# Two groups projected inside the attention units, gelus over pairs of banks, results as one float32 product

### What does this kernel compute?

```python
t = x + conv(_ln_c(x))             # attention over 4096 positions, then a 384 x 384 projection and a batch norm
# in conv: xm = relu(concatenate([softmax(q k) v, x_skip])); y = bn(w_proj @ xm)
t = _to_tokens(t)                  # one row of 384 channels per position
h = gelu(_ln_t(t) @ kron(c_fc_1, c_fc_2).T)     # c_fc_1 is 1536 x 32, c_fc_2 is 1 x 12
out = t + h @ kron(c_proj_1, c_proj_2).T        # c_proj_1 is 32 x 1536, c_proj_2 is 12 x 1
```

### What does the change do?

Group 1 is transposed, projected and made residual (three of its four tiles) within the last group's units too, eight products a unit in place of six. Groups 2 and 3 are projected between the ups of groups 0 and 1. Two banks hold projected tiles in place of three; the gelu works on two pairs of banks, 1024 columns at once, in place of three single banks. GpSimd makes group 0's results alone, once the last group's features are split; groups 1 to 3 go by the float32 product, and two buffers `zs` hold the gathered downs.

```diff
...
-PRODUCTS_AHEAD = (6, 6, 6, 0)
-PRODUCTS_AT = [5] * 6 + [2] * 2 + [5, 5, 4, 3] + [2] * 6 + [3] * 6 + [3] * 3
-assert sum(PRODUCTS_AHEAD) + sum(PRODUCTS_AT) == (NG - 1) * TPC * TERMS
-DOWN_AFTER, Z_COPY_AFTER, Z_TURN_AFTER, LAST_TURN_AT = 6, 15, 19, (8, 10, 11)
-EARLY_TURNS = {4: (0, 0, 5), 5: (0, 1, 4), 6: (0, 2, 5), 11: (1, 0, 6), 12: (1, 1, 6), 13: (1, 2, 6)}
-EARLY_PRODUCTS, PRODUCTS_FROM = 6, 7
-EARLY_OUT = (9, 10, 12, 13)
-NORMALISE_AT, SPLIT_AT = 14, 15
+PAIRS = JT // 2
+PRODUCTS_AHEAD = (6, 6, 0, 0)
+PRODUCTS_AT = [5] * PAIRS + [5] * PAIRS
+assert sum(PRODUCTS_AHEAD) + sum(PRODUCTS_AT) == 2 * TPC * TERMS
+DOWN_AFTER, Z_COPY_AFTER, Z_TURN_AT, LAST_TURN_AT = 3, 8, 14, (2, 3, 4)
+EARLY_TURNS = {4: ((0, 0, 5),), 5: ((0, 1, 4), (1, 0, 7)), 6: ((0, 2, 5), (1, 1, 7)), 7: ((1, 2, 7),)}
+TURN_NO = {(0, 0): 0, (0, 1): 1, (1, 0): 2, (0, 2): 3, (1, 1): 4, (1, 2): 5}
+TURN_AFTER = {(0, 2): (0, 0), (1, 1): (1, 0), (1, 2): (1, 1)}
+THIRD_TURN_AT = NU - 2
+EARLY_PRODUCTS, PRODUCTS_FROM = 8, 7
+EARLY_OUT = {9: (0, 0), 10: (0, 1), 11: (0, 2), 12: (0, 3), 13: (1, 0), 14: (1, 1), 15: (1, 2)}
+NORMALISE_AT, SPLIT_AT = 12, 14
...
-UP_BANKS = (0, 1, 2)
-Z_BANK = 3
-TILE_BANKS = (4, 5, 6)
+TURN_BANKS = (0, 1, 2)
+UP_BANKS = (0, 2)
+Z_BANK = 6
+TILE_BANKS = (4, 5)
...
-RESULTS_POOL = 2
+RESULTS_POOL = 1
...
-def tile_bank(q, t):
-    return TILE_BANKS[t % 2] if q == 0 else TILE_BANKS[((q - 1) * TPC + t) % len(TILE_BANKS)]
-def result_bank(q, t):
-    return TILE_BANKS[((NG - 1 + q - RESULTS_POOL) * TPC + t) % len(TILE_BANKS)]
+def tile_bank(t):
+    return TILE_BANKS[t % len(TILE_BANKS)]
+def turn_no(q, k):
+    return TURN_NO[q, k] if q < 2 else q * KT + k
 def u_bank(q):
...
               for half_kb in (wide[:, TPC * C:2 * TPC * C], fc_raw[:, :])]
-        zs = wide[:, 3072:3584]
+        zs = [wide[:, 3072:3584], wide[:, 3584:4096]]
...
-            for q in range(NG - 1):
+            for q in (1, 0, 2):
...
+                        if g == NG - 1:
+                            pe.wait_ge(xt_copied, len(TURN_NO))
                 for h in range(KPU):
...
-                if g == NG - 1 and i in EARLY_TURNS:
-                    turn_input(*EARLY_TURNS[i])
+                if g == NG - 1:
+                    for turn in EARLY_TURNS.get(i, ()):
+                        turn_input(*turn)
...
-                if n == UNITS - 1:
+                if (g, i) == (NG - 1, THIRD_TURN_AT):
...
                     for k in range(KT):
-                        turn_input(2, k, UP_BANKS[k])
+                        turn_input(2, k, TURN_BANKS[k])
...
-                if q == 0 and k == 2:
-                    pe.wait_ge(xt_copied, 1)
-                if q == 1 and k == 0:
-                    pe.wait_ge(half_kept, NG)
-                if q == 1 or q == NG - 1:
+                if (q, k) == (1, 0):
+                    pe.wait_ge(rows_copied, SEGS)
+                if (q, k) in TURN_AFTER:
+                    pe.wait_ge(xt_copied, TURN_NO[TURN_AFTER[q, k]] + 1)
+                if q == NG - 1:
...
                 for part, src in ((0, xm_hi), (1, xm_lo)):
...
                 for t in range(TPC):
-                    bk = ps[:, tile_bank(q, t), 0:C]
+                    bk = ps[:, tile_bank(t), 0:C]
                     for n, (part, k, w) in enumerate(terms):
...
-                            pe.wait_ge(xt_copied, (q + 1) * KT)
+                            pe.wait_ge(xt_copied, turn_no(q, KT - 1) + 1)
...
-                            if q == 0 and t >= 2 or q == 1 and t < 2:
-                                pe.wait_ge(x1_ready, q * TPC + t - 1)
-                            elif (q, t) > (1, 2):
+                            if (q, t) > (0, 1):
...
             def turn_u(q):
...
+                if q == 0:
+                    pe.wait_ge(half_kept, NG)
...
+                if q == NG - 1:
+                    pe.wait_ge(zt_copied, 1)
                 for t in range(TPC):
...
             def up(q, j):
-                n = q * JT + j
+                n = q * PAIRS + j
...
-                if n < len(UP_BANKS):
-                    pe.wait_ge(xt_copied, 2 * KT + n + 1)
-                pe.wait_ge(g_ready, n + 1)
-                mm(ps[:, UP_BANKS[n % len(UP_BANKS)], :], fc1[:, j * P:(j + 1) * P], uc[:, q % 2, :], start=True, stop=True
-                   ).then_inc(h_ready, 1)
+                if n == 0:
+                    pe.wait_ge(xt_copied, 2 * KT + 2)
+                elif n == 1:
+                    pe.wait_ge(xt_copied, 3 * KT)
+                else:
+                    pe.wait_ge(g_ready, n - 1)
+                for h in range(2):
+                    last = mm(ps[:, UP_BANKS[n % 2] + h, :], fc1[:, (2 * j + h) * P:(2 * j + h + 1) * P], uc[:, q % 2, :],
+                              start=True, stop=True)
+                last.then_inc(h_ready, 1)
             def down(q, r):
-                pe.wait_ge(g_ready, q * JT + 4 * r + 4 + len(UP_BANKS))
+                pe.wait_ge(g_ready, q * PAIRS + 2 * r + 2)
...
                 for c in range(4):
...
+            def result(q, t):
+                n = (q - RESULTS_POOL) * TPC + t
+                pe.wait_ge(z_copied, q + 1)
+                if n == 0:
+                    pe.wait_ge(p2_ready, 1)
+                if n < len(TILE_BANKS):
+                    pe.wait_ge(x1_ready, NG * TPC + n + 1 - len(TILE_BANKS))
+                else:
+                    pe.wait_ge(out_dve, n + 1 - len(TILE_BANKS))
+                mm(ps[:, tile_bank(t), 0:C], zs[q % 2][:, t * P:(t + 1) * P], p2_parts[:, :], start=True, stop=True
+                   ).then_inc(result_ready, 1)
             def turn_z(q):
...
-                if q >= RESULTS_POOL:
-                    if q == RESULTS_POOL:
-                        pe.wait_ge(p2_ready, 1)
-                    for t in range(TPC):
-                        n = NG * TPC + (q - RESULTS_POOL) * TPC + t
-                        if n - len(TILE_BANKS) < NG * TPC:
-                            pe.wait_ge(x1_ready, n + 1 - len(TILE_BANKS))
-                        else:
-                            pe.wait_ge(out_dve, n + 1 - len(TILE_BANKS) - NG * TPC)
-                        last = mm(ps[:, result_bank(q, t), 0:C], zs[:, t * P:(t + 1) * P], p2_parts[:, :], start=True, stop=True)
-                        last.then_inc(result_ready, 1)
-                    return
-                if q >= 1:
-                    pe.wait_ge(zt_copied, q)
                 for t in range(TPC):
-                    last = mm(ps[:, TURN_BANK, Z_AT + t * DR:Z_AT + (t + 1) * DR], zs[:, t * P:(t + 1) * P], sum_parts[:, :],
-                              start=True, stop=True)
+                    last = mm(ps[:, TURN_BANK, Z_AT + t * DR:Z_AT + (t + 1) * DR], zs[q % 2][:, t * P:(t + 1) * P],
+                              sum_parts[:, :], start=True, stop=True)
...
             def phase_c():
-                products = chain(*(project(q) for q in range(1, NG)))
-                for n in range(NG * JT + Z_TURN_AFTER - JT + 1):
-                    q, j = divmod(n, JT)
+                products = chain(project(2), project(3))
+                results = [(q, t) for q in range(RESULTS_POOL, NG - 1) for t in range(TPC)]
+                for n in range(NG * PAIRS + DOWN_AFTER - 1):
+                    q, j = divmod(n, PAIRS)
...
+                        if q == NG - 1:
+                            result(*results.pop(0))
+                            result(*results.pop(0))
...
                         for _ in range(PRODUCTS_AHEAD[q]):
...
                         for _ in range(PRODUCTS_AT[n]):
...
-                    done, step = divmod(n - DOWN_AFTER, 4)
+                    done, step = divmod(n - DOWN_AFTER, 2)
...
-                    if n >= Z_TURN_AFTER and (n - Z_TURN_AFTER) % JT == 0:
-                        turn_z((n - Z_TURN_AFTER) // JT)
+                    if n == Z_TURN_AT:
+                        turn_z(0)
+                    if n >= (NG - 1) * PAIRS and results:
+                        result(*results.pop(0))
+                assert not results
+                for t in range(TPC):
+                    result(NG - 1, t)
             def first_maxima(c, first, count):
                 for t in range(first, first + count):
...
             def phase_b():
-                products = project(0)
+                products = chain(project(0), project(1))
                 for n in range(UNITS):
...
                 for dst, src in qkv_loads:
...
-            act.sem_inc(g_ready, len(UP_BANKS))
             def copy_weights():
...
             def gelu(q, j):
-                n = q * JT + j
+                n = q * PAIRS + j
...
-                if q >= 1 and j % 4 == 0:
-                    act.wait_ge(down_done, (q - 1) * (JT // 4) + j // 4 + 1)
-                act.activation(gel[:, j, :], ps[:, UP_BANKS[n % len(UP_BANKS)], :], ACT.Gelu, scale=gelu_scale[:, 0:1]).then_inc(g_ready, 1)
+                if q >= 1 and j % 2 == 0:
```

(68 more changed lines are left out.)

### Where does the old version spend its time?

The page is one execution under the profiler, slowest core; times in us unless marked ns, Lnnn a source line. Parts: engine busy times, 40 slices in busy tenths (PEclk is TensorE's granted clock), DMA queues, the critical chain, the costliest instruction groups (busy, mean ns, idle before and its releaser), DMA issues.

```text
span 283.2 us, 5898 instructions; the slowest of 8 cores (279.4 to 283.2 us)
## 1 busy us (share of the span) xinstructions
PE 240.9 (85%) x2230; PEld 166.5 (59%) x2230; DVE 206.8 (73%) x543; ACT 189.7 (67%) x297; POOL 167.8 (59%) x137
## 2 busy tenths in 40 slices
PE   0247877998979899999999996997999998996884
PEld 0145653786746777677777774785688544432232
DVE  0796969976747788788887889774258897999133
ACT  2028662676388789989899995787755675757460
POOL 0058653594047878887898879596966010475600
PEclk9999985599998999999999999898899999999599
DMA  2999984000000000000000000706064200012223
GB/s 55 291 289 288 305 194 59 1 1 2 0 2 0 2 0 5 2 2 0 2 2 0 2 2 0 115 17 98 2 113 69 42 2 0 3 37 76 98 103 135
DMA packets 13820, 17.13 MB, mean 60 GB/s; under 512 B 3456, under 2 KB 12928, under 8 KB 13792
## 3 DMA queue, kind: packets, MB, share of 16 engines
q1 hardware_dynamic: 11392, 13.54, 17.4%
q0 software_dynamic: 2112, 3.15, 6.9%
q10 hardware_dynamic: 288, 0.07, 0.1%
HBM read 10.46 MB, written 3.15 MB: 48 GB/s over the span
## 4 chain that ended last, share of the span: by engine, by line
PE 62%; DVE 13%; issue 8%; ACT 7%; POOL 6%; DMA 2%; SPq 0%; DVEq 0%; ACTq 0%; POOLq 0%
PE ps L597 8%; PE ps L544 7%; PE ps L704 7%; PE ps L632 5%; PE ps L630 5%; PE ps L627 5%; PE ps L634 5%; PE ps L581 4%; PE ps L738 3%; PE ps L729 3%; DVE mxp L1235 2%; DMA ln<-in_ln 2%; ACT vq L879 2%; PE ps L754 2%; PE ps L553 2%
## 5 line engine op out<-in xcount | busy, mean ns | idle before, releaser
L1571 POOL TENSOR_TENSOR pool<-pool 128x1024 f16<-128x1024 f32 x45 | 97.4, 2171 | 37.5 <-ACT pool L954 37.2
L1230 DVE TENSOR_REDUCE mxp<-ps 128x1 f32<-128x512 f32 x96 | 64.5, 689 | 17.2 <-PE ps L544 15.5
L950 ACT ACTIVATE pool<-ps 128x1024 f16<-128x1024 f32 x45 | 46.2, 1027 | 19.2 <-PE ps L597 19.0
L954 ACT ACTIVATE pool<-ps 128x1024 f32<-128x1024 f32 x56 | 56.8, 1028 | 1.7 <-PE ps L597 1.7
L630 PE MATMUL ps<-vs,pool 128*128 128x97 f16 x360 | 53.5, 210 | 0.0
L632 PE MATMUL ps<-vs,pool 128*128 128x96 f16 x360 | 53.4, 211 | 0.0
L634 PE MATMUL ps<-vs,pool 128*128 128x97 f16 x360 | 53.4, 210 | 0.0
L992 ACT ACTIVATE pool<-ps,gelu_scale 128x512 f32<-128x512 f32 x48 | 31.0, 691 | 20.7 <-PE ps L729 20.6
L632 PEld LDWEIGHTS ps<-vs,pool 128*128 128x128 f16 x360 | 35.9, 100 | 7.5 <-issue 1.4
L544 PE MATMUL ps<-ks,qs 96*128 96x512 bf16 x96 | 37.5, 396 | 2.9 <-DVE mxp L1230 2.5
L630 PEld LDWEIGHTS ps<-vs,pool 128*128 128x128 f16 x360 | 35.7, 99 | 5.3 <-issue 0.8
(11 more groups left out here) (178 smaller groups left out, 462.7 us busy)
## 6 DMA issues: line engine op xcount, KB each, us to landing
xtok<-in_xtok SPq DMA_DIRECT2D x7, 768.0 KB, 14.2
xtok<-shift_row POOLq DMA_DIRECT2D x4, 768.0 KB, 6.8
out<-xtok SPq DMA_DIRECT2D x3, 768.0 KB, 3.6
wide<-in_x SPq DMA_DIRECT2D x8, 192.0 KB, 12.4
xtok<-in_xtok SPq DMA_DIRECT2D x4, 192.0 KB, 7.0
out<-xtok SPq DMA_DIRECT2D x4, 192.0 KB, 1.9
wp_raw<-in_w_proj_t SPq DMA_DIRECT2D x1, 576.0 KB, 8.3
fc_raw<-in_fc_t SPq DMA_DIRECT2D x3, 192.0 KB, 8.6
```

The source lines that it names most:

```text
L950: act.activation(p_hi[:, i % RING, :].rearrange("p (h n) -> p h n", h=KPU), scores, ACT.Exp, scale=SCALE).then_inc(high_act, 1)
L954: act.activation(p32[:, i % RING, :].rearrange("p (h n) -> p h n", h=KPU), scores, ACT.Exp, scale=SCALE).then_inc(exp_done, 1)
L1230: v.tensor_reduce(mxp[:, t, c:c + 1], ps[:, MAX_BANKS[n % 2], :], AX.X, ALU.max).then_inc(mx_free, 1)
L1571: g.tensor_tensor(p_lo[:, i % RING, :], p32[:, i % RING, :], p_hi[:, i % RING, :], ALU.subtract).then_inc(low_pool, 1)
```

### What were the times without the change?

| | |
|---|---|
| time, median of 3 runs | 285.03 us (284.69 to 285.24) |
| profiled execution | 284.99 us; span 283.2 us on the slowest core (279.4 to 283.2) |
| granted clock, mean of each core | 0.940 to 0.988 |
| busy, share of the span | PE 85%, PEld 59%, DVE 73%, ACT 67%, POOL 59% |
| chain that ended last | PE 62%, DVE 13%, issue 8%, ACT 7%, POOL 6% |
| 220 to 225 us, busy of 5.00 us | PE 5.00, DVE 4.79, ACT 2.88, POOL 0.00 |
| 240 to 245 us | PE 5.00, DVE 4.86, ACT 3.60, POOL 0.81 |
| 255 to 260 us | PE 4.26, DVE 4.77, ACT 4.71, POOL 2.26 |
| 260 to 265 us | PE 1.95, DVE 2.87, ACT 0.82, POOL 5.00, granted clock 0.65 |
| 270 to 275 us | PE 4.87, DVE 2.23, ACT 2.95, POOL 0.00 |

### What was predicted before the run?

TensorE was taken to bound the units, TensorE and VectorE in turn the stretch behind, then the tail. 5.4 - 6.7 - 3.5 + 2 = -2.8 us, with 4.7 less in the tail, together 7.5 us: 277.5 us, range 272.5 to 282.

### What happened to the run time?

Slower: a run takes 0.75% more time than it did.

The changed kernel takes 286.85 us (median of 18 runs) beside 284.75 us of the kernel before in the same runs: ratio 1.0075, 95% interval 1.0056 to 1.0093. It is slower by about 2.1 us; 277.5 us was predicted. Times are medians of all runs, while the ratios leave out those in which one die ran longer than the other at a lower clock (two of the 18 here, one of 5 with results left out, one of 11 with group 1's results on GpSimd). The profiled execution took 286.99 us, its slowest core (core 1) 285.2 us.

A forecast was written before the change was run, and what follows sets the result against it.

The forecast's parts named there:

- The first transposes come 5.4 us later: Late units on TensorE: 36 more products add 5.8 us, an earlier split saves 0.4; first transposes move from 219.6 to about 225.
- VectorE has fewer tiles behind the units, so the last features come sooner: Behind the units: 9 residual tiles instead of 12 on VectorE; last group's transposes come near 259.7 us instead of 262.5.
- 6.7 us for three residual tiles: VectorE behind the units: tiles follow each other every 2.23 us, so three fewer take off 6.7 us.
- 3.5 us for split and normalise steps: VectorE behind the units: some 3.5 us of these steps move into the units and so come off.
- 2 us for waits: Given back because, with two result banks instead of three, TensorE waits for residuals and VectorE for transposes.
- The tail shrinks from 20.7 to 16 us: From the last group's transposes to the end: fewer, paired gelus and handovers, no second group of GpSimd results; 4.7 us less.
- the estimate of 1.05: Tail on ScalarE: 12 gelus of 0.69 us become 6 of an estimated 1.05 us.
- Each late residual or gelu stalls everything behind it: TensorE's in-order queue with two banks: 1.5 us in each of eight tiles, 12 us, giving 289 us; chance of slower 0.08.

### Why was the prediction wrong?

The prediction was faster by 7.5 us, in three parts: the first transposed features come 5.4 us later, the stretch from there to the last group's features is 8.2 us shorter, and the tail behind them 4.7 us shorter. Measured was slower by 2.1 us. Over the eight cores' traces the first features came 3.5 us later (median 221.6 us against 218.1), the stretch was only 2.8 us shorter (40.2 us against 43.0), and the tail was longer on every core: 20.6 to 22.4 us from the copy of the last features, against 19.3 to 20.0.

The main cause is two placements in in-order queues. Group 1's 36 products and its residuals inside the units cost 3.4 us, and ScalarE's copy of the gathered downs, one pair of gelus too late, cost 3.3 us. With both put otherwise, and the pairs of gelus and the float32 results kept, the kernel took 280.15 us beside 285.3 us of the kernel before in the same runs.

- **"The first transposes come 5.4 us later" held in kind.** It was 3.5 us. TensorE went into the first transposes without a wait on all eight cores, so its own queue set them.
- **"VectorE has fewer tiles behind the units, so the last features come sooner" failed.** This step took off 6.7 us for three residual tiles and 3.5 us for split and normalise steps, and gave back 2 us for waits. The 3.5 us had no ground: behind the units VectorE normalises and splits three groups, before as after. The 6.7 us were work taken off as if it were time off the path, and they became waiting: VectorE waited 11.2 us for TensorE's transposed features, against 3.1 us in the profile before. TensorE runs a group's products ahead of the next group's transposes, VectorE has the copy of those transposes ahead of its next tiles, and each in turn stood still. At the start TensorE waited 2.4 us for the bank of group 1's last tile, because VectorE had the last group's finishing steps (2.9 us) ahead of that residual; on six of eight cores the clock then fell to 1.2 GHz. When the two were exchanged on VectorE the wait only moved, and the kernel took 288.03 us, no faster. With group 1's products and four residual tiles put back behind the units, and the two banks kept (one run, 283.82 us), the first features came 4.1 us sooner and the stretch behind them was as long as without that work: 40.3 us against 40.2. From 220 to 255 us TensorE was then busy for 34.1 us in place of 29.5, and its waits for residuals fell from 3.7 to 0.2 us. With the tail's wait gone too this was worth 3.4 us (280.15 against 283.52). The products had left a stage where they fitted into TensorE's waits for one where they cost 4.1 us.
- **The 2.8 us by which the stretch did shrink are not the tiles'**, since it is as short with the tiles put back. Which other part of the change gave them was not tested. The traces show one candidate that the prediction did not count: the four short VectorE steps that split the last group's features took 3.4 us before, beside GpSimd's results of group 1, and TensorE waited 3.1 us for them; with GpSimd's results behind that split they took 0.9 us.
- **"The tail shrinks from 20.7 to 16 us" failed; it was 22.6 us on the slowest core.** The prediction put eight float32 products on TensorE, most of them between the gelus, and named no price and no wait for them. With the results of groups 1 and 2 left out the kernel took 281.28 us, 5.6 us less. The larger part is a wait: ScalarE's copy of group 2's gathered downs stood behind the last group's third pair of gelus, and the first product of those downs, with all of TensorE's queue, waited 1.7 us for it; on three cores the clock fell to the lower level behind the wait, where eight downs took 1.81 us in place of 0.99. With that copy one pair sooner, one number changed, the kernel took 283.52 us: 3.3 us. The tail from the copy of the last features was then 18.7 to 18.9 us, against 16.5 to 16.7 without the results. One product takes 0.65 to 0.84 us of TensorE between other matmuls, yet the eight together cost about 2 us (283.52 against 281.28): most of their time would otherwise have been waiting. The other term of the tail was sized well: a pair of gelus took 1.115 us, against the estimate of 1.05.
- **Giving group 1's results back to GpSimd while the copy stayed late gained nothing clear of the noise**: 285.9 us, 0.95 us less with overlapping intervals. Four products left, but the wait stayed, with a lower clock behind it on all eight cores.
- **"Each late residual or gelu stalls everything behind it", given as the way to a slower time, is close to what happened.** Its size was wrong in kind: not 1.5 us in each of eight tiles, but a few single waits, 3.7 us for residuals and 2.4 us for copied downs, with a lower clock behind some.

What stays open: why, of cores with the same waits, some kept the clock and some did not; and how much of the 3.4 us belongs to the last group's input transposes, which stood one pair of gelus later in the same edit.

### What carries over to other kernels?

Before work is moved from one stage of a full engine to another, look in which stage that engine waits: work taken out of a stage with waits saves little there (36 products of 0.163 us: nothing measurable), and in the fuller stage it is paid for (4.1 us). When the order of handovers changes, list for each in-order queue what stands ahead of the instruction that the other engine waits for; one copy behind one pair of gelus too many cost 3.3 us here. Price a float32 product by its own row and not by the count of matmuls, and then ask how much of it falls into time when the engine would wait anyway.

### What was not expected of the hardware?

- Short VectorE operations between SBUF tiles became long beside GpSimd. In the changed kernel's units a cast of 128 x 128 took 2.04 us where the next takes 0.21, while a low part of 2.18 us ran on GpSimd; both ended within 0.1 us of each other, at 217.1 us. Timelines of the two engines, core 1:

```profile
215.11 2.04 DVE L1410 CAST us<-uf 128x128 f16<-128x128 f32 x1
217.07 0.21 DVE L1411 CAST us<-uf 128x128 f16<-128x128 f32 x1
```

```profile
214.89 2.18 POOL L1600 TENSOR_TENSOR pool<-pool 128x1024 f16<-128x1024 f32 x1
```

The Trainium skill's page "SBUF — State Buffer", section "SBUF: two separate sides", says that VectorE and GpSimd share a pair of ports by a lock held for a whole instruction, and that the loser waits; this trace agrees, with a cast that ends where GpSimd's instruction ends.

On this path it cost little: the first features were copied 0.9 us after TensorE began to transpose them, against 0.5 us before. In the kernel before such a collision stood on the path: TensorE waited 3.1 us for the split of the last group's features. One of the casts of that split, before (core 5, GpSimd busy throughout 260 to 265 us) and after (core 1, GpSimd idle from 259.8 to 260.8 us):

```profile
260.07 0.75 DVE L1384 CAST us<-uf 128x128 f16<-128x128 f32 x1
```

```profile
260.15 0.23 DVE L1410 CAST us<-uf 128x128 f16<-128x128 f32 x1
```

- A float32 product of 384 columns is two matmul records in the trace, 1.54 us for two tiles back to back, 0.77 each, against 0.163 us for a 16-bit product of the same shape: 4.7 times. The Trainium skill's page "FP8 and Floating Point Precision", section "TensorE Precision Notes", gives four passes for true float32; the trace agrees roughly, the measured ratio being somewhat higher.
